# Attention and mixture-of-experts block: projections and the transpose of the maxima moved between the halves of a step, values projected for two tiles at once

### What is the reference?

```python
qkv = (x @ w_qkv).reshape(Bc, Lc, 3, H, HD)
q, k, v = (qkv[:, :, 0], qkv[:, :, 1], qkv[:, :, 2])
q = rope(jnp.transpose(q, (0, 2, 1, 3)), Lc)
k = rope(jnp.transpose(k, (0, 2, 1, 3)), Lc)
v = jnp.transpose(v, (0, 2, 1, 3))
att = jnp.einsum('bhqd,bhkd->bhqk', q, k) * scale
att = jax.nn.softmax(att, axis=-1)
out = jnp.einsum('bhqk,bhkd->bhqd', att, v)
```

### What was edited?

The extra work of a step is issued between its two halves on TensorE and on ScalarE, and the order of the shared banks follows. A v projection now takes two tiles of 128 tokens into one bank of 512 columns, copied by one instruction of ScalarE; so it stands in steps 7 and 11 instead of 7, 10, 11 and 12 of the units concerned, and in 4 steps of the lead-in instead of 8. Steps of the lead-in (negative step numbers) have no halves, and there the extra work stays at the end.

```diff
-V_AT = [7, 10, 11, 12]
+V_AT = [7, 11]
...
-            found.append(("v", u // GROUPS + 1, u % GROUPS % 2 * 4 + V_AT.index(s)))
+            found.append(("v", u // GROUPS + 1, u % GROUPS % 2 * 2 + V_AT.index(s)))
...
-        if 1 <= k <= KT:
+        if 1 <= k <= KT // 2:
             found.append(("v", 0, k - 1))
...
-            for n in range(HG):
+            for n in range(HG // 2):
                 at["score", t, n] = banks
                 banks += 1
         for element in extras_of(t):
             at[element] = banks
             banks += 1
+        if 0 <= t < ALL_STEPS:
+            for n in range(HG // 2, HG):
+                at["score", t, n] = banks
+                banks += 1
...
             def project_v(b, tile):
                 out = bank(at["v", b, tile])
-                for k in range(2):
-                    last = nc.tensor.matmul(out[:, 0:D], xt_sb[:, k, tile * P:(tile + 1) * P],
-                                            w_sb[:, k, :, 2 * HG * HD:3 * HG * HD], start=(k == 0), stop=(k == 1))
+                for n in range(2):
+                    for k in range(2):
+                        last = nc.tensor.matmul(out[:, n * D:(n + 1) * D], xt_sb[:, k, (2 * tile + n) * P:(2 * tile + n + 1) * P],
+                                                w_sb[:, k, :, 2 * HG * HD:3 * HG * HD], start=(k == 0), stop=(k == 1))
                 last.then_inc(bank_filled, 1)
...
+            def extras(t):
+                for kind, *which in extras_of(t):
+                    if kind == "qk":
+                        project_qk(*which)
+                    elif kind == "v":
+                        project_v(*which)
+                    else:
+                        turn_negmax(*which)
...
                         if t >= 1:
                             values(t - 1, i)
+                        if i == 0:
+                            extras(t)
                 else:
...
-                for kind, *which in extras_of(t):
...
+                    extras(t)
                 if turned_at(t):
                     turn_out(t // KT - 1)
...
-                nc.scalar.copy(v_sb[b % 2][:, tile, :, 0:HD],
-                               scores_ps[at["v", b, tile] % RING][:, 0:D].rearrange("p (h d) -> p h d", d=HD)).then_inc(bank_freed, 1)
+                nc.scalar.copy(v_sb[b % 2][:, 2 * tile:2 * tile + 2, :, 0:HD],
+                               scores_ps[at["v", b, tile] % RING][:, :].rearrange("p (n h d) -> p n h d", n=2, d=HD)).then_inc(bank_freed, 1)
...
                 if 0 <= t < ALL_STEPS:
-                    exponentials(t)
+                    exponentials(t, range(HG // 2))
                 for kind, *which in extras_of(t):
...
+                if 0 <= t < ALL_STEPS:
+                    exponentials(t, range(HG // 2, HG))
                 if t > 0 and t % KT == 0:
                     copy_acc(t // KT - 1)
```

More of the change, by code:

```diff
@@ L398, in copy_negmax, with exponentials @@
                 nc.scalar.copy(negmax_t[:, :], scores_ps[at["neg", w, h] % RING][0:M_ROWS * HG * 4, 0:P]).then_inc(bank_freed, 1)
-            def exponentials(t):
-                for n in range(HG):
+            def exponentials(t, heads):
+                for n in heads:
                     act.wait_ge(bank_filled, at["score", t, n] + 1)
```

### Where does the old version spend its time?

How to read it: one execution, slowest core, us unless ns; L and a number is a source line. 1 busy time by engine, 2 the same in 40 slices (tenths; PEclk the granted TensorE clock), 3 DMA queues, 4 the chain that set the end, 5 groups by cost and what they waited for, 6 DMA issues and landing times. The chain is left out here.

```text
span 1271.0 us, 23030 instructions
## 1 busy us (share of the span) xinstructions
PE 1060.6 (83%) x7954; PEld 535.5 (42%) x7955; DVE 882.1 (69%) x1294; ACT 715.0 (56%) x1435; POOL 479.6 (38%) x598
## 2 busy tenths in 40 slices
PE   1999999999999999999999999979445759999300
PEld 0433334433334433334343333359334547777200
DVE  3679888789888789888889899237462325445187
ACT  0158777778777778777778788823011213333113
POOL 5523343343343433442433520012026645555353
PEclk7779999999999999999999999989667879999755
DMA  5123232132332231331331340025588855444397
GB/s 144 41 35 76 77 69 62 49 59 63 90 60 57 62 60 51 102 60 43 77 59 36 82 96 2 2 79 164 156 252 238 268 158 165 141 137 159 106 353 246
DMA packets 95771, 134.57 MB, mean 106 GB/s; under 512 B 12736, under 2 KB 77632, under 8 KB 95680
## 3 DMA queue, kind: packets, MB, share of 16 engines
q1 hardware_dynamic: 76096, 87.11, 25.4%
q0 software_dynamic: 15360, 42.04, 11.9%
q10 hardware_dynamic: 4224, 4.19, 1.0%
HBM read 57.73 MB, written 42.02 MB: 78 GB/s over the span
## 5 line engine op out<-in xcount | busy, mean ns | idle before, releaser
L454 DVE TENSOR_REDUCE negmax<-maxima_ps 128x1 f32<-128x1024 f32 x512 | 624.9, 1224 | 120.9 <-PE maxima_ps L290 117.5
L405 ACT ACTIVATE probs<-scores_ps 128x512 f32<-128x512 f32 x1024 | 557.4, 597 | 100.4 <-PE scores_ps L275 58.8
L290 PE MATMUL maxima_ps<-k_st,q_st 48*128 48x512 f32 x1024 | 373.3, 452 | 22.9 <-DMA k_st<-part 18.3
L275 PE MATMUL scores_ps<-q_st,k_st 50*128 50x512 f32 x1024 | 377.1, 448 | 0.1
L308 PE MATMUL acc_ps<-probs,v_sb 128*32 128x256 f32 x4096 | 328.7, 393 | 9.0 <-ACT acc_sb L412 8.6
L275 PEld LDWEIGHTS scores_ps<-q_st,k_st 50*128 50x128 f32 x1024 | 156.4, 186 | 202.7 <-ACT probs L405 158.8
L523 POOL DMA_DIRECT2D q_st<-part x192 | 96.4, 511 | 237.4 <-PE scores_ps L275 224.4
L290 PEld LDWEIGHTS maxima_ps<-k_st,q_st 48*128 48x128 f32 x1024 | 153.2, 188 | 34.7 <-issue 22.3
L308 PEld LDWEIGHTS acc_ps<-probs,v_sb 128*32 128x32 f32 x4096 | 81.7, 108 | 196.0 <-issue 115.8
L1104 PE MATMUL gate_up_ps<-weights,rows_t 128*128 x448 | 123.9, 401 | 4.1 <-issue 2.5
L1057 POOL DMA_INDIRECT out_dram<-result,result_row x80 | 77.4, 967 | 70.1 <-ACT result L1150 36.4
(11 more groups left out here) (118 smaller groups left out, 843.8 us busy)
## 6 DMA issues: line engine op xcount, KB each, us to landing
q_st<-part POOLq DMA_DIRECT2D x192, 64.0 KB, 4.5
rows_dram<-blank POOLq DMA_DIRECT2D x16, 642.5 KB, 3.7
rows<-rows_dram SPq DMA_DIRECT2D x20, 514.0 KB, 3.8
k_st<-part SPq DMA_DIRECT2D x64, 128.0 KB, 5.1
to_scatter<-rows_dram SPq DMA_DIRECT2D x16, 512.0 KB, 6.0
routed<-out_dram SPq DMA_DIRECT2D x16, 512.0 KB, 8.9
swapped<-raw SPq DMA_DIRECT2D x60, 128.0 KB, 2.0
xt_sb<-in_x_t SPq DMA_DIRECT2D x4, 1024.0 KB, 5.1
```

Source lines behind the costliest of these rows:

```text
L275: nc.tensor.matmul(out[:, :], k_st[w % 2][base:base + ROWS + M_ROWS, n % 2, s % KT * P:(s % KT + 1) * P].bitcast(F32R), q_st[w % 2][base:b ...
L290: mm = nc.tensor.matmul(maxima_ps[n % GROUP_RING][:, kh * HALF:(kh + 1) * HALF], q_st[w % 2][base:base + ROWS, qt // 4, j % 2, qt % 4 * P: ...
L405: nc.scalar.activation(probs[t % PROBS][:, n, :], scores_ps[at["score", t, n] % RING][:, :], ACT.Exp, scale=SCALE).then_inc(bank_freed, 1)
L454: nc.vector.tensor_reduce(negmax[m // KT][:, group_head(m, i), m // 2 % 4:m // 2 % 4 + 1], maxima_ps[n % GROUP_RING][:, :], AX.X, ALU.max, ...
```

### How long did it take before?

| | |
|---|---|
| median of 3 runs | 1273.82 us (1273.5 to 1274.69) |
| the profiled execution | 1272.79 us, span 1271.0 us |
| TensorE matmul busy | 1060.6 us, 83% |
| VectorE busy | 882.1 us, 69% |
| ScalarE busy | 715.0 us, 56% |
| GpSimd busy | 479.6 us, 38% |
| maxima, L454, VectorE | 624.9 us busy in 512 instructions, 1224 ns each |
| exponentials, L405, ScalarE | 557.4 us busy in 1024 instructions, 597 ns each |
| q/k projections, L319, TensorE | 68.0 us busy in 128 matmuls, 658 ns each |

### Faster or slower?

Slower: a run takes 0.56% more time than it did.

The changed kernel took 1279.99 us (median of 8 runs, 1277.97 to 1285.18), the kernel before 1273.88 us (also of 8): a ratio of 1.0056, with a 95% interval of 1.0042 to 1.007. It is slower by about 6 us. The profiled execution took 1277.97 us, the fastest of the eight.

The account below looks back on a forecast made before the run. The prediction took TensorE to be the bound, working back to back in the steady attention. Its terms, 0 - 1 + 0.5 + 2.5, gave +2 us, 1276 us, with a range of 1270 to 1282 us.

Parts of the forecast that it names:

- long splits beside the q/k blocks: VectorE's splits of the maxima in the attention: if long ones are common there, the time rises to 1283 us.
- Moving blocks of projection: TensorE, steady attention: moving a block from a step's end to its middle removes no TensorE time, 0 us.
- The transposes: Transposes of the maxima: TensorE waits about 0.1 us for VectorE's split in most of 32 cases, +2.5 us.
- The v pairs: Steady attention, TensorE: each of 12 paired v blocks saves 0 to 0.2 us, taken as 1 us in all.
- The lead-in: One more v tile beside a q/k block, at most 1.06 us, partly given back by emptier steps later: +0.5 us.

### Why was the prediction right, and where its sizes were off?

The forecast was a small loss by waits at the transposes of the maxima, +2 us, 1276 us with a range up to 1282; measured were 1279.99 us against 1273.88, 0.56% more. The place of the loss was right, its size was not. The forecast held a time within 0.2% of the kernel before for the likeliest (0.45) and gave a slower one 0.37. It named long splits beside the q/k blocks as the way up to 1283 us, without a cause for them, and these are what came. That the time still fell into the range is in part luck: the loss at the transposes (2.5 us forecast, 8.4 measured) and the gain of the v pairs (1 us forecast, 2.4 measured) were both put too low.

The main cause of the outcome is this. The attention runs in 16 units of 16 steps. In the 14 units that have a q/k block in step 4, GpSimd is at work on the rotary embedding when VectorE makes the split of the maxima that the transpose of step 5 needs. The first instruction of the split, a cast of 16 columns, ended only after the instruction that GpSimd was running: in the changed kernel those 14 casts took 0.42 to 1.20 us where an undisturbed one takes 0.17, each ending 0.03 to 0.04 us after a GpSimd instruction, and TensorE stood idle for 6.9 us in all in front of these transposes, where it had not waited at all before. The change removed what had hidden that: in the kernel before, VectorE began the split while the q/k block at the end of step 4 still held TensorE, all of step 5 followed that block, and the transpose came 2.1 to 3.1 us after the split. Now the q/k block stands ahead of the last reduction, the transpose in the middle of step 5, and TensorE waits for the split every time. With GpSimd's rotary arithmetic held back until the scores of step 6, and nothing else undone, all 14 casts took 0.17 us and the kernel 1270.78 us, 0.9987 of the kernel before (1272.56 us in that series).

Point by point:

- Moving blocks of projection was put at 0 us, since the same TensorE work stands between the same neighbours. For TensorE's own time that held: a q/k block held it for 1.92 us before and after. What was left out is that the place of the q/k block also set how much time lay between VectorE's split and the transpose. This is the step that failed. In one unit the transpose came 3.0 us after the split before the change and 1.8 us after it with the transpose alone moved, and TensorE did not wait; with both moved it had waited 1.08 us. With only the transpose moved, the kernel took 1273.39 us (1.0009 of before); with only the transpose put back it took 1271.05 us (0.9992); only both moves together cost 0.56%. Even with the transpose put back, the half units (8 steps each) with the transpose of step 5 lost 2.5 us in all, since casts of 0.6 to 1.2 us then delayed the reduction that frees the bank for the next raw scores.
- The transposes were put at +2.5 us, 0.1 us at most of 32 and a few long ones. Where no q/k block is near (step 13 above all) a transpose lengthened its 8 steps by 0.09 us, 1.5 us in 17, as thought. Step 5 lengthened them by 0.33 to 1.11 us, 6.9 us in the 13 cases between the first and the last copy of the accumulator. The split with an instruction of 1.24 us in the trace before was taken for a rare case; that instruction, a subtraction, also ended 0.03 us after one of GpSimd. The two instructions of an undisturbed split take 0.35 us together, and all 14 splits beside a q/k block were already longer there (0.46 us and more), but hidden.
- The v pairs were put at 1 us saved; they saved 0.2 us each, 2.4 us in 12. The gain goes with the number of blocks, not of columns: two blocks hold TensorE 2.12 us, one of the same columns 1.93.
- The lead-in was put at +0.5 us. The first copy of the accumulator came 0.18 us earlier, but this settles nothing: with the transpose alone moved, and the lead-in as before, the same copy came 2.1 us later than in the kernel before.

1.5 + 6.9 - 2.4 is 6.0 us; the trace shows 5.96 us between ScalarE's first and last copy of the accumulator (735.40 against 729.44), of which there is one in 8 steps of the attention.

The Trainium skill names a mechanism that fits ("SBUF — State Buffer", section "Who interferes with whom"): a cast on VectorE can run in a mode that takes the port pair it shares with GpSimd, and whichever instruction is second is blocked fully until the first has ended. This case's traces agree: 14 of 14 casts ended 0.03 to 0.04 us after GpSimd's instruction, and with GpSimd idle all 14 took 0.17 us. They show the blocking; no run shows the mode or the ports.

Not settled: what follows the last copy of the accumulator differed by up to 3.6 us among the five profiled executions (438.4 to 442.0 us), though no edit touches it. So the medians of the two runs without the loss (the transpose put back, GpSimd held back), 0.08% and 0.13% below the kernel before, aren't put down to the edits; between the two copies those runs were equal to it within 0.12 us.

### What carries over to other kernels?

Before moving a block on a saturated engine, list what other engines do while it runs: the block may cost the same anywhere and still be the cover for a chain elsewhere. A small VectorE instruction whose duration varies in the trace deserves a look at what GpSimd is running at its end; as long as it has slack this costs nothing, and once it hasn't, it cost up to one GpSimd instruction here each time (1.08 us of TensorE's idle time beside an instruction of 1.27). Here a single wait on GpSimd, keeping it out of that stretch, gave the loss back without undoing the change.

### What did the runs show of the hardware that was not expected?

VectorE's casts of 128x16 ran 0.17 us beside an idle GpSimd and up to 1.21 us beside a GpSimd product of 1.28 us, and ended with it to within 0.04 us. The subtraction that follows the cast took 1.24 us once in the kernel before, where 0.17 is usual, and ended 0.03 us after a GpSimd product. The reductions of 1024 columns from PSUM on VectorE showed nothing of the kind: 1.21 to 1.23 us each, with or without a GpSimd product beside them. Eight matmuls of 256 columns in one block took 1.93 us, and four took 1.06.
